# Output projection and second feed-forward spread differently over the steps of an attention block

### Which function is being tuned?

```python
def _attn_b(x, Wq, Wk, Wv, gq, gk, Wo, bo, ln_w, ln_b):   # 16 heads of 64
    x_norm = layernorm(x) * ln_w + ln_b
    q, k = l2norm(heads(x_norm @ Wq)), l2norm(heads(x_norm @ Wk))
    v = heads(x @ Wv)
    align = einsum('bhtd,bhsd->bhts', q, k)
    resonance = sigmoid((align - THRESH) * SHARP)
    modulation = resonance * (q @ gq)[..., :, None] * (k @ gk)[..., None, :]
    collapse = einsum('bhts,bhsd->bhtd', modulation, v)
    return merge_heads(collapse) @ Wo + bo

def _ffn(x, Wg, A, B):                   # 8 experts of rank 16, top 2
    cw = top2_softmax_as_dense(x @ Wg)
    h = einsum('td,edr->ter', x, A)
    return einsum('ter,erd->td', h * cw[..., None], B)

x = x + _attn_a(layernorm(x)); x = x + _ffn(layernorm(x))
x = x + _attn_b(x);            x = x + _ffn(layernorm(x))
```

### What does the change do?

It moves products of blocks 16 to 31 to other steps of the same block. The first half of a projection goes from steps 3 to 6 to steps 1, 2, 4, 5 and 6 (in blocks 16 and 24 it stays in 3 to 6), the second from steps 8 to 11 to steps 8 to 12. The feed-forward's transposes go from step 2 to 3, its first product from steps 5 and 6 to 6 and 7, its gate's sigmoid from 8 to 9, the transpose behind it from 10 to 11, and both halves of its second product into step 14 (13 and 14 before). The gate product goes from step 11 to the end of step 12. VectorE adds the first half of the projection before it takes the feed-forward's top values, not after. The semaphore waits go with the products.

```diff
--- before.py
+++ after.py
@@ -260,8 +260,9 @@
 
 
     KIN = 12
-    WO_STEPS = {3: (0, 1, 2), 4: (3, 4, 5), 5: (6,), 6: (7, 8),
-                8: (0, 1), 9: (2, 3), 10: (4, 5), 11: (6, 7, 8)}
+    WO_A = {1: (0, 1), 2: (2,), 4: (3, 4), 5: (5, 6), 6: (7, 8)}
+    WO_A_NEW = {3: (0,), 4: (1, 2), 5: (3, 4, 5), 6: (6, 7, 8)}
+    WO_B = {8: (0, 1), 9: (2, 3), 10: (4, 5), 11: (6,), 12: (7, 8)}
 
     def d_tp(k):
         return pTb[:, 1024:2048] if k < KIN else pEb[:, 0:1024]
@@ -1030,7 +1031,8 @@
         def gate_q(b):
             _, q0 = block_at(b)
             if b <= 2 * HP:
-                bank_free(SUMMED[TC * b + 12], TURNED[TC * b + 12], b)
+                e = TC * b + (12 if b < 16 else 13)
+                bank_free(SUMMED[e], TURNED[e], b)
             else:
                 t.wait_ge(at.ge, b)
             if b >= 17:
@@ -1063,7 +1065,7 @@
             if i >= 2:
                 key_sums(i - 2)
             b, sc = i // TC, i % TC
-            if sc == 11 and b < 32:
+            if sc == 11 and b < 16:
                 gate_q(b)
             if b <= 16:
                 kq_step(i)
@@ -1071,44 +1073,50 @@
                 continue
             w, k = b - 16, b - 17
 
-            if w < KIN and sc in (3, 8):
+
+            wo_a = WO_A_NEW if w % 8 == 0 else WO_A
+            if w < KIN and sc in (min(wo_a), 8):
                 f = 2 * w + (sc == 8)
                 t.wait_ge(wo.ev, f)
-                if sc == 3 and k >= 1:
+                if sc < 8 and k >= 1:
                     t.wait_ge(ffD.oe, 2 * k)
-                if sc == 3 and w == 0:
-                    t.wait_ge(pr.ce, NCH - PRE)
+                if sc < 8 and w == 0:
                     t.wait_ge(at.ev, 16)
                     t.wait_ge(wl.bWo, 16)
                     t.wait_ge(wl.bbo, 16)
-                if sc == 3 and w == 8:
+                    t.wait_ge(pr.ce, NCH - PRE)
+                    t.wait_ge(pr.cl, NJ)
+                    t.wait_ge(pr.te, NJ)
+                if sc < 8 and w == 8:
                     t.wait_ge(at.ev, 24)
-            if w < KIN and sc in WO_STEPS:
-                for j in WO_STEPS[sc]:
+            if sc == 11 and 0 <= k < KIN:
+                ffn_tw(ffD, k, d_w(k))
+            wo_steps = wo_a if sc < 8 else WO_B
+            if w < KIN and sc in wo_steps:
+                for j in wo_steps[sc]:
                     mm = wo_mm(2 * w + (sc >= 8), j, pP2[:, 0:512])
                     if j == HP:
                         mm.then_inc(wo.mm, 1)
+            if sc == 12:
+                gate_q(b)
             if 0 <= k < KIN:
-                if sc == 2:
+                if sc == 3:
                     if k >= 1:
                         t.wait_ge(ffD.oe, 2 * k)
                     t.wait_ge(at.ge, b)
                     norm_tp(ffD.app, k, xab, ffD.tp, d_tp(k))
-                elif sc == 5:
+                elif sc == 6:
                     t.wait_ge(ffD.xe, k + 1)
                     for dc in range(4):
                         ffn_h_mm(k, d_h(k), dc, by_columns)
-                elif sc == 6:
+                elif sc == 7:
                     for dc in range(4, DC):
                         mm = ffn_h_mm(k, d_h(k), dc, by_columns)
                     mm.then_inc(ffD.hm, 1)
-                elif sc == 10:
-                    ffn_tw(ffD, k, d_w(k))
-                elif sc == 13:
+                elif sc == 14:
                     t.wait_ge(ffD.we, k + 1)
                     t.wait_ge(wo.ev, 2 * min(w + 1, KIN))
                     ffn_o_mm(k, pP2[:, 0:512], 0, by_columns).then_inc(ffD.om, 1)
-                elif sc == 14:
                     t.wait_ge(at.ge, b + 1)
                     ffn_o_mm(k, pP2[:, 512:1024], 1, by_columns).then_inc(ffD.om, 1)
 
@@ -1398,9 +1406,10 @@
                 gated_sums(b - 1)
             if 0 <= k < KIN:
                 d_tp_copy(k)
-                gate_top(ffD, k, d_h(k))
             if 0 <= w < KIN:
                 wo_add(2 * w)
+            if 0 <= k < KIN:
+                gate_top(ffD, k, d_h(k))
             if b == 16:
                 for i in range(16 * TC + 5, 17 * TC):
                     kq_step(i)
@@ -1561,7 +1570,7 @@
                          AF.Sigmoid, bias=-THRESH * SHARP, scale=SHARP
                          ).then_inc(at.sg, 1)
             b, sc = i // TC, i % TC
-            if sc == 8 and 17 <= b < 17 + KIN:
+            if sc == 9 and 17 <= b < 17 + KIN:
                 gate_sig(ffD, b - 17, d_h(b - 17))
 
 
```

### What does the profiler show before the change?

One profiled execution on the slowest core, in us unless ns is written; L12 is line 12 of the kernel. 1 busy time (PEld: TensorE's weight loads), 2 busy tenths in 40 slices (PEclk: granted clock), 3 DMA queues, 4 the chain that ended last, 5 costly groups with the idle time before them and its releaser, 6 DMA issues.

```text
span 1050.2 us, 19039 instructions; the slowest of 8 cores (1042.1 to 1050.2 us)
## 1 busy us (share of the span) xinstructions
PE 902.7 (86%) x6331; PEld 372.3 (35%) x6374; DVE 402.9 (38%) x763; ACT 681.1 (65%) x736; POOL 337.7 (32%) x407
## 2 busy tenths in 40 slices
PE   4589969768888878799999998998999999998884
PEld 2254544324444434333333332333333333332232
DVE  5743010155555551243333332342354444433125
ACT  4630012234545455588999887899888888889952
POOL 3334000135655551954556555443000000000000
PEclk9999979879999999999999998999999999999997
DMA  7699019003344530222221055131112121211011
GB/s 220 153 168 57 7 56 215 20 21 101 121 125 139 156 123 21 62 62 62 62 62 42 22 99 104 42 93 52 41 43 80 41 81 41 81 42 41 1 61 81
DMA packets 35411, 81.48 MB, mean 78 GB/s; under 512 B 13555, under 2 KB 14067, under 8 KB 34294
## 3 DMA queue, kind: packets, MB, share of 16 engines
q1 hardware_dynamic: 19142, 68.70, 22.2%
q0 software_dynamic: 16176, 11.57, 8.5%
HBM read 73.72 MB, written 17.57 MB: 87 GB/s over the span
## 4 chain that ended last, share of the span: by engine, by line
PE 57%; ACT 12%; issue 8%; DVE 7%; DMA 5%; POOL 5%; DVEq 4%; SPq 0%; ACTq 0%; POOLq 0%; another core or an unknown queue 0%
PE pP L631 13%; PE pP L1022 10%; ACT xt L1560 10%; PE pA L1009 5%; PE pB L1009 5%; PE pA L836 3%; PE pP L771 3%; DVEq L1171 2%; PE pB L852 2%; DMA xt<-x 2%; POOL Wb L457 2%; DVE st L1169 1%; PE pB L820 1%; PE pB L710 1%; PE pA L820 1%
## 5 line engine op out<-in xcount | busy, mean ns | idle before, releaser
L1560 ACT ACTIVATE xt<-pB 128x1024 bf16<-128x1024 f32 x256 | 266.0, 1039 | 35.1 <-PE pB L1009 29.1
L1560 ACT ACTIVATE xt<-pA 128x1024 bf16<-128x1024 f32 x256 | 265.9, 1039 | 30.5 <-PE pA L1009 22.9
L1022 PE MATMUL pP<-xt,act 128*64 128x512 bf16 x1024 | 209.0, 405 | 0.7 <-ACT xt L1560 0.7
L631 PE MATMUL pP<-fmA,Wb 128*64 128x512 bf16 x768 | 117.5, 386 | 5.1 <-DVE act L1321 5.1
L1009 PE MATMUL pA<-act,act 64*128 64x512 bf16 x512 | 100.5, 386 | 18.3 <-ACT xt L1560 11.7
L1009 PE MATMUL pB<-act,act 64*128 64x512 bf16 x512 | 100.7, 388 | 8.4 <-ACT xt L1560 7.8
L468 POOL TENSOR_TENSOR rr<-rr,mhalf 128x16 f32<-128x16 f32 (+1 forms) x24 | 91.5, 3811 | 21.0 <-DVE rr L1294 20.3
L1022 PEld LDWEIGHTS pP<-xt,act 128*64 128x64 bf16 x1024 | 56.2, 106 | 117.2 <-issue 117.2
L344 POOL TENSOR_SCALAR veps<-mvD 128x1 f32<-128x1 f32 x16 | 3.5, 219 | 285.3 <-DVE mvD L1172 285.3
L492 POOL TENSOR_TENSOR handle<-act 128x512 bf16<-128x512 bf16 x48 | 49.8, 1038 | 127.0 <-DVE act L1321 83.7
L1321 DVE TENSOR_SCALAR act<-pP,qkb 128x512 bf16<-128x512 f32 x48 | 35.9, 748 | 87.5 <-PE pP L631 86.7
(11 more groups left out here) (193 smaller groups left out, 1202.9 us busy)
## 6 DMA issues: line engine op xcount, KB each, us to landing
xt<-x SPq DMA_DIRECT2D x32, 512.0 KB, 6.2
xb<-xt SPq DMA_DIRECT2D x16, 512.0 KB, 7.0
xt<-rn SPq DMA_DIRECT2D x16, 512.0 KB, 6.0
xt<-rn SPq DMA_DIRECT2D x32, 256.0 KB, 4.2
xt<-xb SPq DMA_DIRECT2D x16, 512.0 KB, 3.6
y<-xt SPq DMA_DIRECT2D x16, 512.0 KB, 2.6
act<-bWk SPq DMA_DIRECT2D x8, 512.0 KB, 5.0
act<-bWq SPq DMA_DIRECT2D x8, 512.0 KB, 5.2
```

Source lines behind the costliest of these rows:

```text
L631: mm = t.matmul(ps[64 * h:64 * h + 64, :], lhsT[:, 64 * h:64 * h + 64], rhs, start=start, stop=stop)
L1022: mm = t.matmul(pP1[64 * a:64 * a + 64, 512 * (b % 2):512 * (b % 2) + 512], act1[:, 1024 * sc + 128 * hp + 64 * a: 1024 * sc + 128 * hp + ...
L1560: s.activation(RB[:, 1024 * (i % 4):1024 * (i % 4) + 1024], psab(i)[:], AF.Sigmoid, bias=-THRESH * SHARP, scale=SHARP).then_inc(at.sg, 1)
```

### How long did it take before?

| | before |
|---|---|
| median of 3 runs | 1053.26 us (1052.71 to 1074.49) |
| profiled execution, its own time | 1051.9 us |
| span of its slowest core | 1050.2 us (cores 1042.1 to 1050.2) |
| TensorE matmul busy | 902.7 us (86%) |
| ScalarE busy | 681.1 us (65%) |
| VectorE busy | 402.9 us (38%) |
| chain that ended last, by engine | PE 57%, ACT 12%, issue 8%, DVE 7% |

### What did the forecast say?

TensorE was taken to bound blocks 17 to 27, with holes of about 1.2 us a block; 0.9 us stay, so 0.25 to 0.3 us a block is won, 3 us over eleven blocks: 1050 us, range 1045 to 1054.5.

### What happened to the run time?

The kernel needs nearly the same time, 0.2% less.

| | time | ratio to the kernel before (95%) |
|---|---|---|
| before, median of 19 runs | 1052.7 us | |
| changed, median of 19 runs | 1049.07 us | 0.998 (0.9971 to 0.999) |

The kernel became about 2 us faster, 0.2%. Some executions of either kernel are longer, with one die at a lower granted clock: the medians take them in, the ratio compares the others alone. The span of the slowest core is 1046.5 us (cores 1037.9 to 1046.5).

A forecast was written before the change was run, and what follows sets the result against it.

The forecast's parts named there:

- TensorE is the bound, and its holes are light steps at ScalarE's pace: Blocks 17 to 27: TensorE busy 19.26 of 20 us; light steps take it 0.66 us, ScalarE's sigmoid about 0.90 us.
- The ceiling taken from the busy share: Most that can be won is TensorE's idle time, 0.74 of 20 us, some 0.66 us a block, plus a little more.
- The later VectorE list gives back most: VectorE's 4.30 us chain begins 1.7 us after step 12's scores, holds step 14 some 0.5 us, ends at about 6.0 us.
- 0.9 us of holes stay: Of about 1.2 us of TensorE holes a block, 0.9 us remain after the change; steps 15 and 0 stay light.
- The sum: Eleven blocks, 17 to 27, each win 0.25 to 0.3 us, which gives 3 us.
- The other side: Later VectorE chain holds steps 14 and 1 another 0.5 us a block; each block grows some 0.25 us, kernel 1056 us.

### Why was the prediction right?

The main cause of the measured outcome, 2.0 us less in blocks 16 to 28 and about 0.2% of the whole, is that the first half of the output projection gave work to step 1, the last of three light steps in a row (scores and key sums alone) in which TensorE waited for ScalarE's sigmoids. With the first half alone moved, the kernel before reached the same time (ratio 0.9975, 17.68 us a block against 17.71 us with the whole change); with it put back in the changed kernel, a block grew to 18.19 us, 0.25 us more than before the change. So the other moves taken together cost time. What they could have won went with the gate product, which now stands at the end of step 12: at the head of that step it makes a block 17.22 us, so of 0.72 us a block that could be had (17.94 to 17.22 us) the change got 0.23 us. Most of the other 0.49 us went into the list of reads and adds that VectorE runs behind the gate product and now begins later, 0.12 us into TensorE's own work.

- **TensorE is the bound, and its holes are light steps at ScalarE's pace: right.** TensorE takes 0.66 us for a step with scores and key sums alone, ScalarE about 0.9 us for a sigmoid. With the sigmoids of blocks 17 to 27 cut to half their columns (1.04 to 0.60 us each), the kernel before lost 0.85 us a block, 17.94 to 17.09 us, and TensorE's waits for ScalarE all but vanished (6.0 us in a window of 180 us before, 0.8 us in one of 170 us then). The prediction put all holes, TensorE's waits within a block, at 1.2 us. Against steps that never wait they were 1.23 us: 0.77 us in steps 15, 0 and 1, 0.21 us in steps 13 and 14, and 0.25 us in step 8, where TensorE waits for VectorE. Steps 12 and 7, which the prediction counted among those that wait for ScalarE, took 0.66 us and did not wait.
- **The ceiling taken from the busy share, 0.66 us a block: too low.** The same run shows 0.85 us from ScalarE's pace alone; the prediction's own 1.2 us was the better figure. The rows give ends of matmuls that are modelled, and the window held little more than a block; over the same 20 us the faster, changed kernel shows less busy time (19.11 against 19.26 us). Over ten blocks of the kernel before the view shows 8.43 us of idle time, about 0.84 us a block, where the distances between starts give 1.23 us. The Trainium skill (Perfetto Trace Analysis, Identifying the Most-Contended Engine) says that matmul busy time is not a good measure of how close TensorE is to roofline, because pipelined instructions look smaller in the trace. That the measure is poor these rows show too, but here it made TensorE look busier than it was; no run tests the reason. Distances between starts of the same product were the safer measure.
- **The later VectorE list gives back most: right, nearly to the number.** This is VectorE's work behind the gate product: gate copy, projection add, row statistics, two feed-forward adds. Forecast were a start 1.7 us and an end 6.0 us after step 12's scores, and 0.5 us of waiting in step 14; the trace has 1.72, 5.85 and 0.42 us. With the sigmoids cut in the changed kernel too, a block stayed at 17.70 us: there VectorE takes over as the limit at once, in steps 14 and 1, so where ScalarE is that fast the change is a loss of 0.6 us a block (17.09 to 17.70 us). When VectorE added the projection before it copied the gate, a block fell to 17.37 us; with the gate product at the head of step 12 to 17.22 us.
- **0.9 us of holes stay: right.** Against steps that never wait (0.66 us without and 1.09 us with two products) the changed kernel loses 0.42 us in step 14 and 0.43 us in steps 15, 0 and 1.
- **The sum was a little too large, 3 us against 2.0 us.** It let eleven blocks win 0.25 to 0.3 us each. By the starts of their scores, ten of them, 17 to 27 without 24, won 3.0 us together: most of them about 0.23 us, blocks 17, 23 and 26 0.4 to 0.6 us. What the sum missed is the eleventh and the ends. Block 24 keeps its first half in steps 3 to 6; it grew by 0.58 us, from 17.94 to 18.52 us, with its steps 1 and 2 still light and a wait of about 0.3 us for VectorE in step 3. Blocks 16 and 28 together took 0.4 us more. In block 16 the first projection product starts 0.76 us after VectorE's last product of block 15 has ended, against 0.36 us in the kernel before. The change moves one other wait behind the wait for that product and adds two; whether this is the cause was not tried.
- **A plain block's 0.23 us, a little under the forecast.** The holes shrank by 0.38 us, from 1.23 to 0.85 us, but TensorE's own work grew by 0.15 us, which was not in the sum: a gate product behind the bias product makes step 12 0.12 us longer than one at its head.
- **The other side, both waits 0.5 us longer and 1056 us, did not come.** Step 14's wait was 0.42 us in all, and step 1 took 1.12 us, 0.03 us more than a step with two products that never waits.

### What carries over to other kernels?

When an engine with fixed work per step feeds another with uneven work, fill first the steps that run at the other engine's pace; two products moved from full steps into such a step cost 0.18 us there (0.92 to 1.10 us) where they cost 0.43 us in a full one. Then read the list of the engine that empties the shared bank: a product that starts its list late (here the gate product, 0.67 us) moves every wait behind it, and its place within one step was worth more (17.71 to 17.22 us a block, 0.12 us of it TensorE's own work) than the whole spreading (17.94 to 17.71 us). Judge such a change by the stretch it acts on, from start to start of one recurring instruction over whole blocks, since the stages ahead of it differ by more from core to core.

### What did the runs show of the hardware?

Changing between kinds of product costs TensorE time of its own. With the one-row bias product between a projection product and the gate product, step 12 took 1.54 us; with the gate product beside the projection product, whose weights have the same shape, 1.42 us, for the same products: 0.12 us for one more change. In the timeline of the kernel with the gate product first, a product that follows one of its own shape starts 0.21 us after it (795.10 to 795.31 us), the scores that follow the bias product 0.33 us after it (795.63 to 795.96 us). The Trainium skill (TensorEngine Tiling (Array Packing), Key Properties) states that a change of tiling mode, not just of the tile, drains TensorE; that would fit, but these runs do not separate a drain from a weight load that came too late to overlap.
